# Two-layer vision tower on one core: first loads on two queues, two more products in three rounded passes, and a new order of steps

## The chip, the cores and the metric

The kernel runs on one core of a Trainium2 chip. The core has five engines that run their own instruction lists and meet at semaphores: TensorE (PE in the profile; its weight loads are PEld), VectorE (DVE), ScalarE (ACT), GpSimd (POOL) and SyncE (SP), which here only issues DMAs. The metric is the device time of one execution in microseconds: the median of several runs, and, for everything read in detail, one profiled execution.

## What is computed

32 images of 96 x 96 x 3 become 1152 tokens of 256 features, and go through five residual blocks. Cut to what matters:

```
h = patches(x) @ W_proj.T + b_proj + pos_emb                     # 36 tokens an image, patch 768 -> 256
n = layernorm(h)                                                 # L0 attention, linear, causal, 16 heads of 16
q, k, v = elu(n@Wq.T+bq)+1, elu(n@Wk.T+bk)+1, n@Wv.T+bv
h = h + (q . cumsum(k v^T)) / max(q . cumsum(k), 1e-6) @ Wo.T + bo
n = layernorm(h)                                                 # L0 ffn: base product plus gated LoRA
h = h + n@base_w.T + base_b + 2 * sum_e softmax(n@router_w.T+router_b)_e (n@lora_A) @ lora_B[e]
n = layernorm(h)                                                 # L1 attention: softmax, causal within an image
h = h + softmax(mask((n@Qw)(n@Kw).T / 16)) @ (n@Vw)
n = layernorm(h)                                                 # L1 ffn: mix with the token before
h = h + sigmoid(xr@W_r.T) * (relu(xk@W_k.T)**2 @ W_v.T)
```

## The kernel before, in words

The 1152 tokens are nine tiles of 128. The first attention works in 11 units of up to three images (108 tokens), taken in six groups: unit 0 alone, then pairs. Every step of every tile, unit or group is a small function, and five strings (`PE_ORDER`, `ACT_ORDER`, `DVE_ORDER`, `POOL_ORDER`, and the code of SP in its own order) write out which step each engine does when. A word such as `ffn:3` is step ffn of tile 3; on PE the digits behind `@` are the PSUM banks that it takes. Each engine does its list strictly in order, so a step that waits holds up everything behind it on that engine. Nothing is scheduled at run time.

The steps that the change and the prediction touch, by their names in the strings:

- Start. SP loads the projection's weights and tile 0's x in three pieces each (L305 to L309), then tile 1's x, the position rows and so on. ScalarE rounds a piece to the 32-bit rounded format (`first`, `xh`, giving the high part), and VectorE or GpSimd subtract it from the original for the low part (`first`, `xl`). PE's `tok:i` is tile i's projection: 18 rounded passes, three for each of the six 128-deep slices (`product3`, L488): high x high, high x low, low x high.
- Position rows: a DMA on ScalarE's queue repeats the table of 36 rows five times into `posrep` in DRAM, SP reads rows from there into `h`, GpSimd adds the projection's bias (`pb`, L405), and VectorE's `hF:i` adds the projection.
- Normalization n of tile i: VectorE `st`, `mv`; GpSimd `rs` (power -0.5); ScalarE `xa` applies it; PE `tr` turns the tile; ScalarE `ch`, `c1`, `c2`, `c3` copy it to SBUF. For the first normalization `ch` gives the high part and VectorE's `cl` the low part, since keys, queries and values (`k`, `q`, `v`) are three-pass products.
- `bias` on VectorE prepares vectors once `vecs` has landed. `ka`, `kf`, `cm`, `qa`, `qf`, `sp` make features, `S`, `mk`, `av`, `den`, `bc`, `an` the linear attention, `wo` its output product.
- `ffn:i` (L630) is the base, router and LoRA product of 272 columns, `vv:i` (L659) the second attention's values. Both are plain full-precision products (`product`, L494) of two instructions, which the profile shows as four records.
- `ga`, `sc`, `sm`, `ex`, `pt`, `pc`, `pv`, `h3` are the second attention, `xd`, `xr`, `xk`, `rk`, `kr`, `out`, `rv`, `o` the last block. `maskadd:i` on GpSimd builds tile i's additive mask.

Of the kernel before, what the change touches and what calls it, by code (L numbers as in the profile page):

```python
# [67 lines left out]
tr2:0@6 q:4.1@0 tr0:8@1 v:7@2 av:5@3 ffn:1@5 v:8@4 den:4@0 k:5.0@3 k:5.1@1 ga:0@6 vv:0@7 wo:4@2 zt:1@0 bc:4@3671
tr1:3@4 lo:1 ffn:2@0 S:6@2136 sc:0@7 q:5.0@5 q:5.1@4 tr1:4@1 v:9@2 av:6@3 S:7@6514 den:5@7 v:10@3 ffn:3@2 zt:2@5
tr2:1@6 pt:0@7 lo:2 ga:1@5 pv:0@6 vv:1@7 av:7@1 bc:5@4056 zt:3@7 wo:5@1 lo:3 tr2:2@7 sc:1@3 S:8@1045 tr3:0@6 ga:2@2  # L70
vv:2@7 pt:1@3 S:9@6012 tr1:5@7 av:8@4 pv:1@5 tr2:3@3 sc:2@7 wo:6@0 ga:3@6 vv:3@4 pt:2@3 av:9@1 S:10@2576 pv:2@4
ffn:4@3 tr3:1@0 sc:3@1 tr1:6@2 av:10@5 ffn:5@6 wo:7@7 pt:3@4 zt:4@0 ffn:6@1 pv:3@2 lo:4 wo:8@5 zt:5@4 tr3:2@0 rk:0@7
# [12 lines left out]
pc:1 c1:5 c2:3 ex:2 ea:3 ev:3 pc:2 xa3:1 xa1:6 c3:1 c1:6 le:4 ex:3 gt:4 pc:3 le:5 zc:4 gt:5 le:6 xa3:2 gt:6 zc:5 c3:2
xa1:7 kr:0 c1:7 xa2:4 zc:6 kr:1 xa3:3 c2:4 xa1:8 c3:3 le:7 xa2:5 c1:8 gt:7 ea:4 xa2:6 ev:4 zc:7 c2:5 c2:6 le:8 ea:5
gt:8 ea:6 ev:5 xa2:7 zc:8 c2:7 ex:4 ea:7 pc:4 ex:5 xa2:8 ev:6 pc:5 c2:8 ex:6 ex:7 ev:7 pc:6 xa3:4 ea:8 pc:7 xa3:5 ev:8
c3:4 c3:5 ex:8 kr:2 pc:8 xa3:6 kr:3 c3:6 xa3:7 kr:4 c3:7 xa3:8 kr:5 c3:8 kr:6 kr:7 kr:8
# [19 lines left out]
pb:3 pb:4 pb:5 rs0:2 qk:0.0 qk:0.1 rs0:3 pb:6 hb:2 hb:3 pb:7 pb:8 xl:4 maskadd:5 qk:1.0 qk:1.1 xl:5 rs0:4 maskadd:6
hb:4 xl:6 rs0:5 xl:7 maskadd:7 qk:2.0 rs1:0 hb:5 qk:2.1 hc:0 xl:8 maskadd:8 rs0:6 hb:6 qk:3.0 rs1:1 qk:3.1 rs1:2 hc:1
rs0:7 hc:2 hb:7 rs2:0 rs0:8 hb:8 qk:4.0 qk:4.1 rs1:3 hc:3 rs1:4 rs2:1 hc:4 qk:5.0 qk:5.1 rs2:2 rs3:0 rs1:5 rs2:3 xd:0  # L110
hc:5 rs3:1 rs1:6 hc:6 xd:1 rs3:2 rs1:7 xd:2 hc:7 rs2:4 rs3:3 rs1:8 rs2:5 o:0 hc:8 rs2:6 xd:3 o:1 rs2:7 rs2:8 rs3:4
rs3:5 xd:4 rs3:6 rs3:7 xd:5 xd:6 o:2 o:3 rs3:8 xd:7 o:4 xd:8 o:5 o:6 o:7
# [1057 lines left out]
```

## Time and profile before

| | us |
|---|---|
| median of 3 runs | 180.82 (180.7 to 182.84) |
| profiled execution | 179.51 |
| its span | 177.7 |
| PE, DVE, ACT, POOL busy | 164.8, 118.7, 103.7, 107.0 |

The profiled execution's own time is 1.8 us longer than its span, which runs from the first to the last recorded instruction. Busy times of the engines overlap in time. PE's instructions are pipelined, so the duration of one matmul is longer than the distance to the next; the distances, or the chain of waits, show what a product costs. A matmul of full precision appears as two records.

### The profile page before, as it was taken

Reading aid. Unit: us, or ns where it says so; the run is one execution under the profiler, and the core shown is the slowest. Engines: PE = TensorE matmul, PEld = TensorE weight load, DVE = VectorE, ACT = ScalarE, POOL = GpSimd, SP = SyncE. Lnnn points to the kernel's source line nnn. Section 1 sums busy time; section 2 is a strip of 40 time slices with the busy share of each in tenths; the row PEclk is TensorE's granted clock in tenths of the full one; section 3 lists DMA queues with packets and bytes.
Section 4 is the critical chain, followed back from the end, with each engine's and each line's share of the span. In section 5 each row is a group of like instructions: output and inputs, shape, how many; then the busy total and the mean of one; then the engine's idle time right before and its main releaser. Section 6 shows DMA issues by size and latency. Waiting matters only on the chain.

```text
span 177.7 us, 4558 instructions
## 1 busy us (share of the span) xinstructions
PE 164.8 (93%) x1612; PEld 143.7 (81%) x1612; DVE 118.7 (67%) x375; ACT 103.7 (58%) x298; POOL 107.0 (60%) x239
## 2 busy tenths in 40 slices
PE   1558889999999999999999999999999999999992
PEld 0448879798988898788888787988988999999981
DVE  5536439678699878788778868956772646565722
ACT  4526366894566476577658457245586668473540
POOL 6778698988887568463363237144589323468421
PEclk9999999999999999999999999999999999999998
...
DMA packets 9824, 10.66 MB, mean 60 GB/s; under 512 B 1925, under 2 KB 8773, under 8 KB 9797
## 3 DMA queue, kind: packets, MB, share of 16 engines
...
q8 instruction: 13, 0.21, 0.5%
...
q14 instruction: 9, 0.07, 0.1%
...
## 4 chain that ended last, share of the span: by engine, by line
PE 84%; SPq 3%; POOL 3%; DMA 3%; issue 2%; DVE 1%; ACT 1%; ACTq 0%; POOLq 0%; DVEq 0%
PE bank L496 39%; PE bank L491 23%; PE bank L607 5%; PE bank L566 5%; PE bank L532 5%; DMA h<-posrep 3%; PE bank L647 2%; PE bank L593 2%; SPq L307 2%; POOL h L408 1%; PE bank L581 1%; PE bank L679 1%; POOL x_lo L412 1%; SPq L309 1%; PE bank L641 1%
## 5 line engine op out<-in xcount | busy, mean ns | idle before, releaser
L419 POOL TENSOR_SCALAR ln_ve<-ln_mv 128x1 f32<-128x1 f32 x36 | 8.4, 233 | 37.4 <-DVE ln_mv L963 35.7
L773 ACT ACTIVATE ln_xn<-h,ln_nb,ln_rs 128x256 f32<-128x256 f32 x36 | 21.5, 597 | 10.3 <-POOL ln_nb L425 10.1
L1021 DVE TENSOR_TENSOR S<-bank,mask 108x432 f32<-108x432 f32 (+1 forms) x44 | 23.3, 583 | 1.8 <-PE bank L566 1.4
L422 POOL TENSOR_TENSOR ln_rs<-ln_ve,mhalf 128x1 f32<-128x1 f32 x36 | 20.9, 581 | 3.0
L491 PE MATMUL bank<-wp_hi,x_hi 128*128 128x256 f32 x48 | 16.0, 332 | 3.0 <-DVE x_lo L945 2.3
L491 PE MATMUL bank<-wp_hi,x_lo 128*128 128x256 f32 x48 | 15.2, 316 | 0.0
L491 PE MATMUL bank<-wp_lo,x_hi 128*128 128x256 f32 x48 | 15.1, 315 | 0.0
L957 DVE BATCH_NORM_STATS2 ln_st<-h 128x6 f32<-128x256 f32 x36 | 14.7, 419 | 0.3
L491 PEld LDWEIGHTS bank<-wp_hi,x_hi 128*128 128x128 f32 x48 | 10.7, 222 | 4.5 <-DVE x_lo L945 2.6
L532 PE MATMUL bank<-ident,ln_xn 128*128 128x128 f32 x72 | 13.8, 280 | 0.0
L412 POOL TENSOR_TENSOR x_lo<-xT,x_hi 128x768 fp32r<-128x768 f32 x7 | 12.8, 1834 | 0.0
L425 POOL TENSOR_SCALAR ln_nb<-ln_mv,ln_rs 128x1 f32<-128x1 f32 x36 | 10.3, 285 | 3.5
L723 ACT ACTIVATE x_hi<-xT 128x768 fp32r<-128x768 f32 (+1 forms) x11 | 8.0, 725 | 7.6 <-DMA xT<-in_x_dram 7.6
L1109 DVE SCALAR_TENSOR_TENSOR xr<-xd,rm,kx 128x128 f32<-128x128 f32 x18 | 6.4, 397 | 8.4 <-POOL xd L459 5.4
L532 PEld LDWEIGHTS bank<-ident,ln_xn 128*128 128x128 f32 x72 | 8.8, 142 | 2.9 <-issue 1.3
L491 PEld LDWEIGHTS bank<-wp_lo,x_hi 128*128 128x128 f32 x48 | 10.8, 225 | 0.0
L491 PEld LDWEIGHTS bank<-wp_hi,x_lo 128*128 128x128 f32 x48 | 10.7, 224 | 0.0
L566 PE MATMUL bank<-qs,kx 32*108 32x216 f32 (+1 forms) x176 | 10.7, 357 | 0.0
L607 PE MATMUL bank<-S,vpad 108*32 108x108 f32 (+1 forms) x352 | 10.2, 256 | 0.0
L401 POOL TENSOR_SCALAR_AFFINE_SELECT maskadd<-maskadd 128x144 f32<-128x144 f32 (+9 forms) x25 | 8.0, 319 | 3.6
L815 ACT ACTIVATE qs<-qT,parity 128x216 f32<-128x216 f32 (+2 forms) x24 | 9.1, 443 | 1.5 <-DVE qT L988 1.5
L496 PE MATMUL bank<-wcat,xn1T 128*128 128x272 f32 x36 | 9.9, 398 | 0.0
...
## 6 DMA issues: line engine op xcount, KB each, us to landing
xT<-in_x_dram SPq DMA_DIRECT2D x8, 384.0 KB, 6.0
out_dram<-o_sb SPq DMA_DIRECT2D x9, 128.0 KB, 1.7
...
h<-posrep SPq DMA_DIRECT2D x1, 512.0 KB, 7.1
xT<-in_x_dram SPq DMA_DIRECT2D x3, 128.0 KB, 4.2
h<-posrep SPq DMA_DIRECT2D x1, 384.0 KB, 7.9
...
h<-posrep SPq DMA_DIRECT2D x2, 128.0 KB, 4.7
```

The costliest lines, as they stand in the source:

```text
L412: nc.gpsimd.tensor_tensor(x_lo[:, i % 2, :, :], xT[:, i % NX, :, :], x_hi[:, i % 2, :, :].bitcast(F32), ALU.subtract).then_inc(s["x_lo_poo ...
L422: nc.gpsimd.tensor_tensor(L.rs[:, i:i + 1], L.ve[:, i:i + 1], mhalf[:, :], ALU.pow).then_inc(L.rstd_done, 1)
L425: nc.gpsimd.tensor_scalar(L.nb[:, i:i + 1], L.mv[:, i, 0:1], L.rs[:, i:i + 1], -1.0, ALU.mult, ALU.mult).then_inc(L.rstd_done, 1)
L491: ins = nc.tensor.matmul(out_ap, lhs, rhs, start=(n == 0), stop=(n == len(terms) - 1))
L496: ins = nc.tensor.matmul(out_ap, lhs, rhs, start=(n == 0), stop=(n == len(pairs) - 1))
L532: ins = nc.tensor.transpose(o[:, k * P:(k + 1) * P], L.xn[:, i % 2, k * P:(k + 1) * P], ident[:, :])
L566: ins = nc.tensor.matmul(o[j][0:t, f * 2 * t:(f + 1) * 2 * t].rearrange("p (e t) -> p e t", e=2), kx[32 * j:32 * j + 32, f, 1 + UO[u]:1 + ...
L607: ins = nc.tensor.matmul(o[32 * j:32 * j + 32, f * t:(f + 1) * t], vpad[0:t, u % 3, 4 * f + j, 32 * e:32 * e + 32], S[0:t, u % 2, j, 2 * f ...
L773: nc.scalar.activation(L.xn[:, i % 2, :], h[:, i, :], ACT.Identity, bias=L.nb[:, i:i + 1], scale=L.rs[:, i:i + 1]).then_inc(L.xn_done, 1)
L815: ins = nc.scalar.activation(qs[:, g % 2, f, e, 0:w], qT[:, g % 2, f, 0:w], ACT.Copy, scale=parity[:, e:e + 1])
L957: nc.vector.bn_stats(ln[n].st[:, i, :], h[:, i, :]).then_inc(ln[n].stats_done, 1)
L1021: nc.vector.tensor_tensor(S[0:t, u % 2, j, :, 0:t], bank[BANK[f"S:{u}"][j]][0:t, 0:4 * t].rearrange("p (h t) -> p h t", h=4), mask01[0:t, ...
```

## The change

- The three weight pieces go to ScalarE's queue (its first three instructions); SP issues the pieces of x.
- The position table and the bias row are loaded into the later output buffers, added there once by GpSimd (`table`), and repeated by a DMA from there into `posrep`. The nine `pb` steps are gone. On SP, x1, Wk and Wq now stand ahead of this write, and the position rows, x3, the vectors and all else behind it.
- `ffn` becomes a three-pass product: ScalarE's `chi` and VectorE's `clo` split the weights, `c1` now writes the high part and VectorE's new `d1` the low part.
- `vv` becomes a three-pass product: `vwh` and `vwl` split the weights into the place of the projection's split weights, ScalarE's new `e2` and VectorE's new `d2` split tile i into the place of the projection's split x. Both wait until all nine `tok` are done. `c2` still writes the unrounded copy for the scores.
- Only three masks are kept; masks 3 to 8 wait until the mask three before has been used.
- All four strings are new.

On SP, the stretch behind tile 0's loads. Before, from the last piece of x (names: `S` is the staging place of weights, `h` the residual, `vecs` the vectors):

```order
L309 DMA xT<-in_x_dram 128x256
L295 DMA rows<-in_L_tok_b_proj_dram 128x256
L282 DMA xT<-in_x_dram 128x768
L301 DMA h<-posrep 128x256 [waits pos_repeated] x2
L316 DMA vecs<-in_L_attn_bq_dram 128x2x1
L316 DMA vecs<-in_L_attn_bk_dram 128x2x1
L316 DMA vecs<-in_L_ffn_mu_r_dram 128x2x1
L316 DMA vecs<-in_L_ffn_mu_k_dram 128x2x1
L291 DMA S<-in_L_attn_Wk_dram 128x2x256
```

and in the change:

```order
L304 DMA S<-in_L_attn_Wq_dram 128x2x256
L332 DMA posrep<-o_sb 36x5x256 [waits table_ready]
L295 DMA xT<-in_x_dram 128x768
L304 DMA S<-in_L_attn_Wv_dram 128x2x256
L314 DMA h<-posrep 128x256 [waits pos_repeated] x2
L295 DMA xT<-in_x_dram 128x768 [waits x_lo_ready]
L342 DMA vecs<-in_L_attn_bq_dram 128x2x1
L342 DMA vecs<-in_L_attn_bk_dram 128x2x1
L342 DMA vecs<-in_L_ffn_mu_r_dram 128x2x1
L342 DMA vecs<-in_L_ffn_mu_k_dram 128x2x1
L308 DMA rows<-in_L_attn_bv_dram 128x256
```

The vectors moved from ahead of Wk to behind two waits, one for the table and one for its copy in DRAM.

On VectorE, from the end of `bias` (the steps on `vecs`) to the first low part of the normalized tiles. Before:

```order
L937 TENSOR_SCALAR bq<-vecs 128x2
L941 TENSOR_REDUCE parity<-headmask 128x2
L925 TENSOR_TENSOR L_attn_Wk_lo<-S,L_attn_Wk_hi 128x512
L925 TENSOR_TENSOR L_attn_Wq_lo<-S,L_attn_Wq_hi 128x512
L951 TENSOR_TENSOR h<-bank,h 128x256 x2
L957 BN_STATS ln_st<-h 128x6
L925 TENSOR_TENSOR L_attn_Wv_lo<-S,L_attn_Wv_hi 128x512
L963 BN_AGGR ln_mv<-ln_st 128x2
L957 BN_STATS ln_st<-h 128x6
L963 BN_AGGR ln_mv<-ln_st 128x2
L969 TENSOR_TENSOR xn_lo<-bank,xn_hi 128x2x128 x2
```

and in the change:

```order
L979 TENSOR_SCALAR bq<-vecs 128x2
L983 TENSOR_REDUCE parity<-headmask 128x2 [waits headmask_ready,bias_ready]
L993 TENSOR_TENSOR h<-bank,h 128x256 [waits pos_loaded,tok_mm]
L993 TENSOR_TENSOR h<-bank,h 128x256 [waits tok_mm]
L999 BN_STATS ln_st<-h 128x6 [waits hF_ready] x2
L1005 BN_AGGR ln_mv<-ln_st 128x2 [waits ln0_stats_done] x2
L993 TENSOR_TENSOR h<-bank,h 128x256 [waits later_pos_loaded,tok_mm]
L999 BN_STATS ln_st<-h 128x6 [waits hF_ready]
L993 TENSOR_TENSOR h<-bank,h 128x256 [waits tok_mm]
L1005 BN_AGGR ln_mv<-ln_st 128x2 [waits ln0_stats_done]
L999 BN_STATS ln_st<-h 128x6 [waits hF_ready]
L1011 TENSOR_TENSOR xn_lo<-bank,xn_hi 128x2x128 [waits ln0_xnT_ready]
```

The splits of Wk, Wq and Wv moved ahead of `bias`, and the additions of tiles 2 and 3, with a wait for the later positions, ahead of the first low part.

On PE, around the first ffn product. Before:

```order
L491 MATMUL bank<-L_attn_Wv_hi,xn_lo 108x256
L496 MATMUL bank<-wcat,xn1T 128x272 x2
L566 MATMUL bank<-qs,kx 108x216 x8
L491 MATMUL bank<-wp_hi,x_hi 128x256
L491 MATMUL bank<-wp_lo,x_hi 128x256
```

and in the change:

```order
L555 MATMUL bank<-ident,ln_xn 128x128 x4
L514 MATMUL bank<-wcat_hi,xn_hi 128x272
L514 MATMUL bank<-wcat_lo,xn_hi 128x272
L514 MATMUL bank<-wcat_hi,xn_lo 128x272
L514 MATMUL bank<-wcat_hi,xn_hi 128x272
L514 MATMUL bank<-wcat_lo,xn_hi 128x272
L514 MATMUL bank<-wcat_hi,xn_lo 128x272
L514 MATMUL bank<-wp_hi,x_hi 128x256
```

Two full-precision instructions became six rounded ones.

The diff, cut to its core:

```diff
 PE_ORDER = """
-spread:@0 tok:0@1 tok:1@2 tok:2@3 tr0:0@4 tr0:1@5 k:0.0@6 k:0.1@7 tok:3@0 q:0.0@1 q:0.1@2 v:0@4 v:1@5 gm:@6 den:0@3
+spread:@0 tok:0@1 tok:1@2 tok:2@3 tok:3@4 tr0:0@5 tr0:1@6 k:0.0@7 k:0.1@0 q:0.0@1 tr0:2@2 q:0.1@3 v:0@4 k:1.0@5
...
 DVE_ORDER = """
-zeros: first:0 first:1 first:2 xl:1 bias: wl:0 wl:1 hF:0 hF:1 st0:0 wl:2 mv0:0 st0:1 mv0:1 cl:0 cl:1 kf:0.0 cm:0.0
+zeros: first:0 first:1 first:2 xl:1 wl:0 wl:1 wl:2 bias: hF:0 hF:1 st0:0 st0:1 mv0:0 mv0:1 hF:2 st0:2 hF:3 mv0:2 st0:3
+cl:0 mv0:3 cl:1 clo: kf:0.0 cm:0.0 cl:2 qf:0.0 vp:0 qf:0.1 kf:0.1 cm:0.1 kf:1.0 cm:1.0 kf:1.1 vp:1 qf:1.0 fl:0 cm:1.1
...
-        xn1T = sb("xn1T", [P, 2, KT, P])
+        xn1_hi, xn1_lo = [sb(n, [P, 2, KT, P], F32R) for n in ("xn1_hi", "xn1_lo")]
+        xn2_hi, xn2_lo = x_hi[:, :, 0:KT, :], x_lo[:, :, 0:KT, :]
+        vw_hi, vw_lo = wp_hi[:, 0:KT, :], wp_lo[:, 0:KT, :]
...
+            load_x0(0)
+            sp.dma_start(postab, a["L0_tok_pos_emb"]).then_inc(s["table_loaded"], 16)
+            v = a["L0_tok_b_proj"].rearrange("(o n) -> o n", o=1)
+            sp.dma_start(bproj, v.to_broadcast([NTOK, E])).then_inc(s["table_loaded"], 16)
+            load_x0(1)
+            load_x0(2)
             load_x(1)
+            load_w(SPLIT[0], w_raw[SPLIT[0]], w_loaded[SPLIT[0]])
+            load_w(SPLIT[1], w_raw[SPLIT[1]], w_loaded[SPLIT[1]])
+            sp.wait_ge(s["table_ready"], 1)
+            sp.dma_start(posrep.rearrange("(o r) e -> r o e", o=5),
+                         postab.rearrange("r (o e) -> r o e", o=1).to_broadcast([NTOK, 5, E])
+                         ).then_inc(s["pos_repeated"], 16)
+            load_x(2)
+            load_w(SPLIT[2], w_raw[SPLIT[2]], w_loaded[SPLIT[2]])
             load_pos(0, 0, "pos_loaded")
             load_pos(1, 1, "pos_loaded")
+            load_next_x(3)
...
+            def table_step():
+                pool.wait_ge(s["table_loaded"], 32)
+                nc.gpsimd.tensor_tensor(postab, postab, bproj, ALU.add).then_inc(s["table_ready"], 1)
...
-                product(o[:, 0:NCAT], [(xn1T[:, i % 2, k, :], wcat[:, k, :]) for k in range(KT)]
-                        ).then_inc(s["ffn_mm"], 1)
+                product3(o[:, 0:NCAT], [((xn1_hi[:, i % 2, k, :], xn1_lo[:, i % 2, k, :]),
+                                         (wcat_hi[:, k, :], wcat_lo[:, k, :])) for k in range(KT)]
+                         ).then_inc(s["ffn_mm"], 1)
...
-                product(o[:, 0:E], [(xn2T[:, k, i * P:(i + 1) * P], wT["L1_attn_Vw"][:, k, :]) for k in range(KT)]
-                        ).then_inc(s["v1_mm"], 1)
+                product3(o[:, 0:E], [((xn2_hi[:, i % 2, k, :], xn2_lo[:, i % 2, k, :]), (vw_hi[:, k, :], vw_lo[:, k, :]))
+                                     for k in range(KT)]).then_inc(s["v1_mm"], 1)
...
+            for p in range(PIECES):
+                c = slice(p * CP, (p + 1) * CP)
+                nc.scalar.dma_start(wp_raw[:, c, :], a["L0_tok_W_proj"].rearrange("(c p) e -> p c e", p=P)[:, c, :]
+                                    ).then_inc(wp_loaded[p], 16)
...
+            def xn1_lo_step(i):
+                dve.wait_ge(ln[1].xnT_ready, i + 1)
+                if i >= 2:
+                    dve.wait_ge(s["ffn_mm"], i - 1)
+                nc.vector.tensor_tensor(xn1_lo[:, i % 2, :, :],
+                                        bank[BANK[f"tr1:{i}"][0]][:, 0:KT * P].rearrange("p (k t) -> p k t", k=KT),
+                                        xn1_hi[:, i % 2, :, :].bitcast(F32), ALU.subtract
+                                        ).then_inc(s["xn1_lo_ready"], 1)
```

## Rows read from the trace of the kernel before

**Rows 1.** The page: busy us (share) xinstructions; slices of the span in tenths

```profile
PE 164.8 (93%) x1612; PEld 143.7 (81%) x1612; DVE 118.7 (67%) x375; ACT 103.7 (58%) x298; POOL 107.0 (60%) x239
PE   1558889999999999999999999999999999999992
PEclk9999999999999999999999999999999999999998
```

**Rows 2.** Timeline of PE: start us, duration us, line, operation, count, idle before

```profile
13.81 0.58 PE L491 MATMUL bank<-wp_hi,x_hi 128*128 128x256 f32 x1 [2.34 <-DVE x_lo L945]
...
18.52 0.58 PE L491 MATMUL bank<-wp_hi,x_hi 128*128 128x256 f32 x1 [0.51 <-POOL x_lo L412]
...
23.91 0.32 PE L491 MATMUL bank<-xn_hi,L_attn_Wk_hi 128*128 128x108 f32 x1 [0.63 <-DVE xn_lo L969]
...
25.30 0.34 PE L491 MATMUL bank<-wp_hi,x_hi 128*128 128x256 f32 x1
...
27.52 0.21 PE L491 MATMUL bank<-xn_hi,L_attn_Wq_hi 128*128 128x108 f32 x1
```

**Rows 3.** Chain of waits: start us, length us, where the chain is

```profile
65.43 0.87 PE bank L496 x4
66.30 0.71 PE bank L491 x6
67.00 0.92 PE bank L496 x4
...
172.41 0.38 ACT kact L884
```

**Rows 4.** Timeline of VectorE in the start, columns as in rows 2

```profile
13.69 0.84 DVE L932 TENSOR_SCALAR bk<-vecs 128x2 f32<-128x2 f32 x1
...
14.75 0.16 DVE L941 TENSOR_REDUCE parity<-headmask 128x2 f32<-128x8 f32 x1
...
18.05 0.42 DVE L951 TENSOR_TENSOR h<-bank,h 128x256 f32<-128x256 f32 x1 [1.59 <-PE bank L491]
...
18.73 0.67 DVE L925 TENSOR_TENSOR L_attn_Wv_lo<-S,L_attn_Wv_hi 128x512 fp32r<-128x512 f32 x1
```

**Rows 5.** Groups by line and shape: count | busy us, mean ns | idle before, releaser

```profile
L969 DVE TENSOR_TENSOR xn_lo<-bank,xn_hi 128x256 fp32r<-128x256 f32 x9 | 3.7, 418 | 4.2 <-ACT xn_hi L723 4.2
...
L723 ACT ACTIVATE xn_hi<-bank 128x256 fp32r<-128x256 f32 x9 | 3.3, 379 | 3.9 <-PE bank L532 3.9
...
L412 POOL TENSOR_TENSOR x_lo<-xT,x_hi 128x768 fp32r<-128x768 f32 x7 | 12.8, 1834 | 0.0
...
L408 POOL TENSOR_TENSOR h<-h,rows 128x256 f32<-128x256 f32 x9 | 7.2, 822 | 0.2 <-DMA h<-posrep 0.2
```

**Rows 6.** Busy time by stretch: PE, PEld, DVE, ACT, POOL, clock, DMA

```profile
50.00:60.00 10.00, 9.88 (x133) 8.37 (x133) 9.69 (x22) 5.21 (x13) 8.25 (x15) 1.00 0.01 2
```

**Rows 7.** Timeline of SP, columns as in rows 2; L307 weights, L316 vectors

```profile
0.79 0.43 SPq L307 DMA_DIRECT2D S<-in_L_tok_W_proj_dram  x1
...
2.88 2.13 SPq L307 DMA_DIRECT2D S<-in_L_tok_W_proj_dram  x1
...
7.46 0.91 SPq L316 DMA_DIRECT2D vecs<-in_L_attn_bq_dram  x1
...
9.44 0.47 SPq L316 DMA_DIRECT2D vecs<-in_L_ffn_mu_k_dram  x1
```

**Rows 8.** DMA issues: count, KB each, median us from issue to landing

```profile
xT<-in_x_dram SPq DMA_DIRECT2D x8, 384.0 KB, 6.0
out_dram<-o_sb SPq DMA_DIRECT2D x9, 128.0 KB, 1.7
...
h<-posrep SPq DMA_DIRECT2D x1, 512.0 KB, 7.1
...
rows<-in_L_tok_b_proj_dram SPq DMA_DIRECT2D x1, 128.0 KB, 5.0
...
vecs<-in_L_ffn_mu_k_dram SPq DMA_DIRECT2D x1, 1.0 KB, 3.5
```

More of the change, by code:

```diff
@@ L68 @@
[L68 to L72, printed above, removed]
@@ new lines @@
+k:1.1@6 q:1.0@7 v:1@2 v:2@1 den:0@4 q:1.1@3 tr0:3@0 gm:@5 bc:0@6274 v:3@1 den:1@3 S:0@0246 tok:4@7 bc:1@3502 av:0@4
+tok:5@6 tr0:4@7 S:1@0235 k:2.0@4 k:2.1@1 q:2.0@6 q:2.1@7 av:1@0 tok:6@2 tr0:5@3 S:2@5416 den:2@0 wo:0@7 k:3.0@2
+k:3.1@3 tok:7@4 bc:2@5016 av:2@2 q:3.0@7 S:3@4301 tr1:0@5 wo:1@6 q:3.1@2 tr0:6@3 tr0:7@4 ffn:0@7 tok:8@5 k:4.0@0
+k:4.1@1 den:3@3 zt:0@4 av:3@6 lo:0 bc:3@2543 tr1:1@0 wo:2@6 v:4@7 ffn:1@0 S:4@2345 v:5@1 tr2:0@6 q:4.0@7 q:4.1@2
+ga:0@3 zt:1@4 av:4@5 tr0:8@6 lo:1 sc:0@7 S:5@3142 k:5.0@5 k:5.1@0 pt:0@6 den:4@7 tr1:2@1 q:5.0@3 av:5@2 v:6@4
@@ L77 @@
+tr1:8@7 tr3:3@2 rk:0@1 lo:7 ffn:8@4 pt:5@3 tr2:6@5 out:0@0 ga:6@2 tr3:4@7 pv:5@1 zt:8@0 sc:6@3 vv:6@5 lo:8 rk:1@2
+pt:6@6 tr2:7@7 rk:2@0 out:1@1 ga:7@3 tr2:8@5 out:2@4 ga:8@2 sc:7@0 pv:6@1 sc:8@3 pt:7@7 tr3:5@6 vv:7@4 vv:8@5 pt:8@2
+rk:3@0 pv:7@1 pv:8@7 out:3@3 tr3:6@6 rk:4@4 rk:5@5 out:4@2 tr3:7@0 tr3:8@1 rk:6@7 out:5@6 out:6@3 rk:7@4 rk:8@2
+out:7@5 out:8@0
 """
 ACT_ORDER = """
-spread: first:0 first:1 first:2 xh:1 wh:0 wh:1 xh:2 wh:2 xh:3 xa0:0 xa0:1 ch:0 ch:1 ka:0.0 lora2: ka:0.1 qa:0.0 qa:0.1
@@ L85 @@
[L85 to L88, printed above, removed]
+spread: first:0 first:1 first:2 xh:1 wh:0 wh:1 wh:2 xh:2 xh:3 xa0:0 xa0:1 ch:0 ch:1 lora2: chi: xa0:2 ka:0.0 xa0:3
@@ L108 @@
[L108 to L112, printed above, removed]
+ident: heads: mask: maskadd:0 table: maskadd:1 maskadd:2 xl:2 xl:3 rs0:0 rs0:1 hb:0 hb:1 rs0:2 rs0:3 hb:2 hb:3 qk:0.0
@@ L166, in vit_tower_kernel @@
         ident = sb("ident", [P, P])
-        rows = sb("rows", [P, 4 * E + NE])
-        bproj, bv, bo, baseb = [rows[:, k * E:(k + 1) * E] for k in range(4)]
-        routb = rows[:, 4 * E:4 * E + NE]
+        rows = sb("rows", [P, 3 * E + NE])
+        bv, bo, baseb = [rows[:, k * E:(k + 1) * E] for k in range(3)]
+        routb = rows[:, 3 * E:3 * E + NE]
         vecs = sb("vecs", [P, 4 * KT])
@@ L223, in vit_tower_kernel @@
         o_sb = sb("o_sb", [P, 2, E])
+        postab, bproj = o_sb[0:NTOK, 0, :], o_sb[0:NTOK, 1, :]
         class LN:
@@ L386, in maskadd_step @@
             def maskadd_step(i):
-                m, first = maskadd[:, i, :], i * P - TAIL
+                m, first = maskadd[:, i % 3, :], i * P - TAIL
+                if i >= 3:
+                    pool.wait_ge(s["nmax_ready"], i - 2)
                 link(nc.gpsimd.memset(m, 0.0))
@@ L403, in maskadd_step @@
                 ins.then_inc(s["maskadd_ready"], 1)
-            def pos_step(i):
-                pool.wait_ge(s["pos_loaded" if i < 2 else "later_pos_loaded"], 32)
-                pool.wait_ge(s["bproj_loaded"], 16)
-                nc.gpsimd.tensor_tensor(h[:, i, :], h[:, i, :], bproj, ALU.add).then_inc(s["pos_ready"], 1)
             def x_lo_step(i):
@@ L742, in spread_step, with cat_step, vw_step, xn2_hi_step @@
                      ).then_inc(s["spread_ready"], 1)
+            def cat_step():
+                act.wait_ge(s["cat_loaded"], 16)
+                copy(wcat_hi[:, :, :], wcat).then_inc(s["cat_hi_ready"], 1)
+            def vw_step():
+                act.wait_ge(w_loaded["L1_attn_Vw"], 16)
+                act.wait_ge(s["tok_mm"], NT)
+                copy(vw_hi, wT["L1_attn_Vw"][:, :, :]).then_inc(s["vw_hi_ready"], 1)
+            def xn2_hi_step(i):
+                act.wait_ge(ln[2].turned, i + 1)
+                act.wait_ge(s["tok_mm"], NT)
+                if i >= 2:
+                    act.wait_ge(s["v1_mm"], i - 1)
+                copy(xn2_hi[:, i % 2, :, :], bank[BANK[f"tr2:{i}"][0]][:, 0:KT * P].rearrange("p (k t) -> p k t", k=KT)
+                     ).then_inc(s["xn2_hi_ready"], 1)
             def lora_step():
@@ L891, in rk_step @@
                                      ).then_inc(s["kact_ready"], 1)
[L893 removed]
+            run({"first": first_step, "wh": w_hi_step, "spread": spread_step, "lora2": lora_step, "vwh": vw_step, "e2": xn2_hi_step, "chi": cat_step, "gcp": g_step,
                  "wvhalf": wv_step, "xh": x_hi_step, "xa0": apply_step(0), "xa1": apply_step(1), "xa2": apply_step(2),
```

128 lines of the change are left out of this document (72 added, 56 removed).

## The prediction

> **What bounds the kernel now.** Read the page's busy line and its slices first [rows 1]: TensorE (PE) is busy 93% of the span, and its row of slices shows where it is not: a thin start, and the last slice. In between it stands at 8 or 9, while VectorE and GpSimd are busy for 67% and 60% of the span. So the kernel has three stretches: a start set by loads and by the first normalization, a dense stretch in which a microsecond of PE work is a microsecond of time, and a short tail. Next comes PE's own timeline [rows 2]: tile 1's projection starts at 13.81, tile 2's at 18.52; its 18 passes end where the transposes start, about 22.5, at 0.21 us each. The first keys start at 23.91, and from there PE works on until 172.41, where the chain of waits leaves it [rows 3]. Tile 3's projection, 18 passes, stands behind the keys: 25.30 to 27.52, or 2.22 us. By pitch that is 256 columns at 1.2 GHz in the first case and near 2.4 GHz in the second, though the page's clock row shows 9 in all slices but the last.
>
> Why the keys start at 23.91 is read backwards: the addition on VectorE that finishes tile 1's projection (hF:1) started at 18.05 [rows 4], as soon as the projection was done, and 5.86 us of statistics, GpSimd's power, normalization, transposition and splitting follow. The position rows and the vectors were there earlier, so they cost nothing before.
>
> **The three-pass products (ffn and vv).** Three neighbours in the chain give the prices at the higher clock [rows 3]: a full-precision product of 256 columns (wo, four records) 0.87, the six rounded passes of a values step (v) 0.71, the full-precision ffn product of 272 columns 0.92. In three passes the ffn product is 0.71 x 272/256 = 0.755, so 0.165 saved, nine times: 1.5 us. The vv product has wo's shape and becomes v's: 0.87 - 0.71 = 0.16, nine times: 1.4 us. With tile 3's rate instead (2.22/18 x 6 = 0.74 per six) the two give 2.4; if the wider ffn passes cost no more than v's, 3.3. I take 2.9, all of it in the dense stretch, because the rows are PE's path itself.
>
> **What they cost elsewhere.** Eighteen subtractions on VectorE like the one of the first normalization, 0.418 each, or 7.5 us, nine copies on ScalarE at 0.379, or 3.4 us, and four single splits of weights [rows 5]. GpSimd loses nine position additions at 0.822 (7.4 us) and gets one back. VectorE has 119 of 178 us in use [rows 1], cover enough in the mean; but between 50 and 60 us it is busy 9.69 of 10 [rows 6], and the new d1 stands on a tile's path between copy and ffn product. From below nothing, since PE has other tiles' work; from above all nine d1, 9 x 0.418 = 3.8. I take 0.3, near the lower end, because only one stretch is that full. If the cover is gone, ffn of the first tiles is late. Masks 3 to 8 move from GpSimd's start to places behind waits for the second softmax's minimum, with later normalizations queued behind them; GpSimd has 40% of the span free, so I cost that at nothing. The operands in retired places add no wait that I find: the last projection tile stands ahead of the first vv by rows of the order.
>
> **The start.** With the weight pieces on ScalarE's queue, SP reaches x1 and Wk, Wq early. An issue takes 0.43 to 0.47 with 0.05 between [rows 7], so SP has done eight at 0.79 + 8 x 0.5 = 4.8 (6.4 if one stalls 2.13 like the third weight piece). Then it waits: the table is added on GpSimd only when bproj has landed. Issued third, at 1.8, with the 5.0 that bproj took [rows 8], that is 6.8; the addition, 0.82, ends at 7.6. Now posrep is written, and SP stops again until that has landed, with pos, x3, vecs, rows, later pos, cat and lora all queued behind it. No row shows this write; a store of 128 KB into a quiet queue took 1.7, the 512 KB from posrep into a full one 7.1 [rows 8]. I take 4.0, between them, as some 0.9 MB (x1, Wk, Wq) stand ahead: landed at 11.6. Two pos issues and x3 end at 13.1, the last vector's issue starts 2.0 later (7.46 to 9.44 [rows 7]), and it lands 3.5 after that [rows 8], at 18.5.
>
> In the new order VectorE does bias ahead of hF:0. Bias takes 13.69 to 14.91 = 1.2 [rows 4], hF:0 another 0.34: hF:1 at 20.0. From there to the keys 5.86 as before, less the 0.67 of a weight split that no longer stands in between: 25.2. A second path runs to the same place: hF:2 and hF:3 now stand ahead of cl:0 and need the later positions. Their second issue starts near 18.0 (four rows of 0.5 and one position issue behind the vectors) and lands 5.0 to 7.1 later [rows 8], at 23.0 to 25.1; five small steps (18.05 to 18.73 is two of them [rows 4], so 1.7) and cl:0, 0.42, give the keys at 25.1 to 27.2. I take the nearer end, because at 18 us the queue has had longer to drain. Tile 3 needs x3: issued at 12.6, landed at 18.6 by the 6.0 of an x [rows 8]; a copy, GpSimd's split of 1.83 [rows 5] and 2.22 of passes end by 24. The paths meet: keys at 25.4 (23.1 with a write of 1.7, 28.5 with 7.1).
>
> Before, the same point of work (keys next, four tiles projected) is 23.91 + 2.22 = 26.1. So the start gains 0.7, ends +3.0 and -2.4. The faster first tile itself is worth nothing: PE would only wait longer for tr0:0. On the loads the Trainium skill's page DMA: Bandwidth & Descriptors (Issuing engines are not separate DMA queues) says that two issuing engines share the same 16 DMA engines and save issue time alone. By it nothing beyond issue time can come, which is how I counted; a sum that took two queues as double bandwidth would have the keys where the first rival has them.
>
> **The tail** keeps its last steps (rk:8, out:7, out:8): 5.3 us from 172.41 to the end, unchanged.
>
> **Sum** against the profiled execution, 179.51 us around a span of 177.7: -2.9 + 0.3 - 0.7 = -3.3, or 176.2. The median of the three runs, 180.82, lies 0.7% above that execution; in its scale 180.82 - 3.3 = **177.5 us**.
>
> **The rivals.**
> - *The start is early* (0.23). The write of posrep lands in about 2 us, and all behind it follows: keys at 23.1. For it: 1.7 for a store. Against it: 0.9 MB ahead in the queue. Start 3.0, products 2.9, nothing lost: -5.9, or 174.9.
> - *The products' gain is given back* (0.10). d1 and d2 make ffn and vv wait: -0.7 - 2.9 + 3.8 = 0.2, or 181.0. For it: the 9.69 of 10. Against it: PE has neighbours' work ready all through the dense stretch.
> - *The clock stays low longer* (0.05). With new gaps between tiles 1, 2 and 3 the passes of tile 3 also run at 0.21: 18 x 0.21 = 3.8 in place of 2.22, so +1.6: 179.1. Rows 2 show the lower level outlasting two projections with gaps around them. The Trainium skill's page TensorE: Matmul & The Clock Gate (Part 1) has the low clock as the default that sustained work releases; by that rule new gaps count against the change, and the trace agrees as far as the 0.21 of tile 2 goes.
> - *SP's new wait makes it slower* (0.07). One mechanism: the write of posrep behind the loads, and everything behind it on SP. Above 4.0 each microsecond of its landing is one of the keys. The gain of 3.3 is used up at 7.3; at 9.5 the time is 180.82 + 2.2 = 183.0. For it: 7.1 was measured in a full queue. Against it: at 7.6 us less has been queued than at the time of that row.
>
> **How the numbers follow.** The forecast (0.55) covers keys at 24 to 27 and products of 2.4 to 3.3: 175.7 to 179.6. About 2% is what a measurement of this kernel can tell from no change: faster means under 177.2, slower over 184.4. Half the forecast (0.27) and the first rival (0.23) lie under: 0.50. The other half, the second and third rivals and part of the last (0.04) lie within: 0.47. The rest, 0.03, is a landing above 11. The range takes in the forecast, the early start down to 173, and the given-back gain at 181.
>
> **What the profile would show.** Six records of about 0.12 us in place of four in ffn and vv. SP idle for posrep between some 8 and 12. The bias step on VectorE near 18.5, with hF:0 right behind it, and keys near 25.4 with no projection of tile 3 after them. If keys come before 24 the write was quick; if ffn records follow waits for VectorE's d1, cover was lacking. ScalarE waits for lora and cat ahead of its first feature step; I cost that at nothing, since PE has the other keys, q and tr0:2 to do first, and a gap there would make the start wrong. New gaps of PE past 60 us would make me wrong in the dense stretch.

## The result and the profile after

The changed kernel takes 182.44 us (median) against 179.70 of the kernel before on the same chip: a ratio of **1.0132, 95% interval 1.0098 to 1.0165**. It is 1.3% slower, where I had forecast 1.8% faster. The profiled execution took 182.81 us, with a span of 181.0 against 177.7. Ratios are over undisturbed runs (two of the changed kernel's 20 are left out, one of them of 268.4 us at a mean granted clock of 0.576), and so are not quite the quotients of the medians.

The page of the changed kernel, the lines that answer to [rows 1]: busy time, then PE's busy share and its granted clock in 40 slices of 4.5 us.

```profile
PE 165.7 (92%) x1648; PEld 148.1 (82%) x1648; DVE 123.4 (68%) x395; ACT 107.5 (59%) x309; POOL 101.7 (56%) x231
...
PE   1695839999999999999999999999999999999992
...
PEclk9997885599999999999999999999999999999998
```

PE is a little busier than before (165.7 us, 164.8 before), although its products got cheaper: waiting alone cannot do that, some of its work got longer. The clock row says where: slices 4 to 8 stand at 7, 8, 8, 5, 5, and in the last two of them, 27 to 36 us, the row of busy shares says 9. Busy time by stretch (PE, PEld, DVE, ACT, POOL, granted clock, DMA) gives the size:

```profile
10.00:20.00 10.00, 8.14 (x46) 7.93 (x46) 5.14 (x18) 2.54 (x4) 5.42 (x7) 0.83 0.72 179
20.00:30.00 10.00, 6.56 (x38) 5.89 (x38) 4.08 (x11) 4.56 (x10) 7.26 (x15) 0.81 1.09 358
30.00:40.00 10.00, 10.00 (x72) 9.73 (x72) 5.82 (x18) 6.46 (x20) 1.49 (x3) 0.68 0.09 34
40.00:50.00 10.00, 10.00 (x146) 8.64 (x144) 5.45 (x14) 6.74 (x20) 5.98 (x7) 1.00 0.28 81
```

From 30 to 40 PE is busy for the whole 10.00 us and gets 72 instructions done; in the next 10 us, 146, many of them smaller ones. PE's timeline (start, duration, line, operation, idle before) has the two edges of that stretch; it answers to [rows 2]:

```profile
22.95 0.44 PE L555 MATMUL bank<-ident,ln_xn 128*128 128x128 f32 x2 [0.87 <-ACT ln_xn L815]
25.97 0.36 PE L514 MATMUL bank<-xn_hi,L_attn_Wk_hi 128*128 128x108 f32 x1 [2.58 <-DVE xn_lo L1011]
26.12 0.42 PE L514 MATMUL bank<-xn_lo,L_attn_Wk_hi 128*128 128x108 f32 x1
26.34 0.42 PE L514 MATMUL bank<-xn_hi,L_attn_Wk_lo 128*128 128x108 f32 x1
...
36.12 0.39 PE L514 MATMUL bank<-xn_lo,L_attn_Wq_hi 128*128 128x216 f32 x1
36.33 0.29 PE L514 MATMUL bank<-xn_hi,L_attn_Wq_lo 128*128 128x216 f32 x1
36.46 0.28 PE L514 MATMUL bank<-L_attn_Wv_hi,xn_hi 128*108 128x256 f32 x1
```

PE idles 0.87 us ahead of the second transpose and 2.58 ahead of the first keys. Behind them passes start every 0.21 us up to 36.2 and every 0.12 from there: the levels of 1.2 and 2.4 GHz. In the kernel before, the passes of the keys stand 0.11 apart from the second on:

```profile
24.07 0.28 PE L491 MATMUL bank<-xn_lo,L_attn_Wk_hi 128*128 128x108 f32 x1
24.18 0.27 PE L491 MATMUL bank<-xn_hi,L_attn_Wk_lo 128*128 128x108 f32 x1
```

Why the keys stand at 25.97 is read on VectorE (it answers to [rows 4]) and in the chain of waits:

```profile
16.77 0.87 DVE L974 TENSOR_SCALAR bk<-vecs 128x2 f32<-128x2 f32 x1 [3.11 <-DMA vecs<-in_L_ffn_mu_k_dram]
...
18.11 0.76 DVE L993 TENSOR_TENSOR h<-bank,h 128x256 f32<-128x256 f32 x2
...
23.92 0.42 DVE L993 TENSOR_TENSOR h<-bank,h 128x256 f32<-128x256 f32 x1 [4.18 <-DMA h<-posrep]
...
25.50 0.41 DVE L1011 TENSOR_TENSOR xn_lo<-bank,xn_hi 128x256 fp32r<-128x256 f32 x1
```

```profile
6.54 3.61 DMA posrep<-o_sb
...
15.93 7.89 DMA h<-posrep
...
140.29 0.74 PE bank L514 x6
...
144.97 0.71 PE bank L514 x6
```

The write of posrep took 3.61, the later positions landed 7.89 after their issue, at 23.8, and cl:0 stood behind them. The last two lines are an ffn product and a six-pass product of 256 columns, at 0.74 and 0.71: these prices came out as worked out from [rows 3].

### The profile page after: what moved, and what is told of

Same layout as the page of the kernel before. It is cut to its first block, busy times and chain, and to the rows that moved or that the text cites. A ratio compares the mean times of both kernels' runs of the same rounds, so it can differ in the third digit from the quotient of the medians.

```text
span 181.0 us, 4653 instructions
## 1 busy us (share of the span) xinstructions
PE 165.7 (92%) x1648; PEld 148.1 (82%) x1648; DVE 123.4 (68%) x395; ACT 107.5 (59%) x309; POOL 101.7 (56%) x231
## 4 chain that ended last, share of the span: by engine, by line
PE 79%; DMA 6%; POOL 4%; SPq 3%; DVE 2%; issue 2%; ACT 1%; ACTq 0%; POOLq 0%; DVEq 0%
PE bank L514 30%; PE bank L519 27%; PE bank L630 5%; PE bank L589 5%; PE bank L555 5%; DMA h<-posrep 4%; PE bank L671 2%; DMA posrep<-o_sb 2%; PE bank L616 2%; PE bank L703 1%; PE bank L604 1%; SPq L342 1%; SPq L308 1%; PE bank L665 1%; DVE ln_st L999 1%
## 5 line engine op out<-in xcount | busy, mean ns | idle before, releaser
L514 PE MATMUL bank<-wp_hi,x_hi 128*128 128x256 f32 x66 | 21.0, 318 | 1.9 <-POOL x_lo L435 1.9
L514 PE MATMUL bank<-wp_lo,x_hi 128*128 128x256 f32 x66 | 19.7, 299 | 0.0
L514 PE MATMUL bank<-wp_hi,x_lo 128*128 128x256 f32 x66 | 19.7, 298 | 0.0
L514 PEld LDWEIGHTS bank<-wp_hi,x_hi 128*128 128x128 f32 x66 | 13.8, 209 | 2.7 <-POOL x_lo L435 2.1
L467 POOL TENSOR_TENSOR qk<-qT,kcum 128x216 f32<-128x216 f32 (+2 forms) x12 | 7.2, 606 | 13.7 <-DVE qT L1060 8.8
L514 PEld LDWEIGHTS bank<-wp_hi,x_lo 128*128 128x128 f32 x66 | 13.7, 208 | 0.0
L514 PEld LDWEIGHTS bank<-wp_lo,x_hi 128*128 128x128 f32 x66 | 13.6, 207 | 0.1
L514 PE MATMUL bank<-xn_hi,L_attn_Wk_hi 128*128 128x216 f32 (+2 forms) x24 | 7.9, 330 | 2.8 <-DVE xn_lo L1011 2.8
L489 POOL TENSOR_TENSOR o_sb<-rt,h 128x256 f32<-128x256 f32 x8 | 5.8, 735 | 8.1 <-DVE rt L1190 8.1
L630 PE MATMUL bank<-S,vpad 108*32 108x108 f32 (+1 forms) x352 | 10.2, 256 | 0.0
L519 PE MATMUL bank<-L_ffn_W_v_T,kact 128*128 128x256 f32 x36 | 9.4, 384 | 0.6 <-ACT kact L932 0.6
```

The lines of the kernel that those rows point to most:

```text
L514: ins = nc.tensor.matmul(out_ap, lhs, rhs, start=(n == 0), stop=(n == len(terms) - 1))
L519: ins = nc.tensor.matmul(out_ap, lhs, rhs, start=(n == 0), stop=(n == len(pairs) - 1))
L630: ins = nc.tensor.matmul(o[32 * j:32 * j + 32, f * t:(f + 1) * t], vpad[0:t, u % 3, 4 * f + j, 32 * e:32 * e + 32], S[0:t, u % 2, j, 2 * f ...
```

## The experiments

My theory after the result: the loss is the clock, which falls while PE waits for the keys and stays at 1.2 GHz for 10 us in a stretch where PE is the bound. The rivals: the late keys and positions are the loss themselves; the products are worth nothing; or VectorE and ScalarE could not feed a faster PE there.

**Filling PE's gaps.** A step of passes that nobody reads is put into the order of PE, between tiles 1 and 2, between the two transposes and ahead of the keys:

```diff
+fill_step: n x matmul(bank 7, wp_hi[:, 0, 0:P], wp_hi[:, 0, :])
-... tok:1@2 tok:2@3 tok:3@4 tr0:0@5 tr0:1@6 k:0.0@7
+... tok:1@2 fill:0.15@7 tok:2@3 tok:3@4 tr0:0@5 fill:1.7@7 tr0:1@6 fill:2.22@7 k:0.0@7
```

> The changed kernel (182.4) with extra passes of 256 columns on TensorE, their result overwritten unread, in the three gaps of its start: 15 between the projections of tiles 1 and 2 (gap of 2.0), 7 between the first two transposes (0.87), 22 ahead of the first keys (2.58). Theory: the granted clock falls in these gaps and stays at 1.2 GHz until 36 us; about 48 passes from 26.1 to 36.2 take 0.213 each in place of about 0.111, so 4.9 of the loss. Then the passes from 26 on take about 0.11 from the start and the time is 182.4 - 4.9 = 177.5. Rival A, the late positions and the late keys themselves are the loss: keys still near 26, nothing changes, 182.4. Rival B, the fillers are in the way of the projections: keys later by up to 2, 184.4. Rival C, the dense stretch cannot use the clock there, because VectorE and ScalarE feed it: passes are fast but gaps take their place, 180 to 182.

Measured: 177.70 us, ratio 0.9902 [0.9883, 0.9922]. The kernel with 44 more instructions is 4.7 us faster than the changed kernel by the medians, 4.1 by the ratios. The keys started at 26.33, later than in the changed kernel, so late keys as such are not the loss, and the granted clock was 1.00 in every stretch up to 160 us.

> As the kernel with fillers, but only the last two gaps are filled (7 and 22 passes), not the one ahead of tile 2's projection. Theory as there: the clock was back at its higher level by 19.2 in the changed kernel, so the fall that lasts comes from the last two gaps alone: 177.5, the same as with all three filled. Variant: the gap ahead of tile 2 counts too, and the clock is still low for a part of 26 to 36: 179 to 181. Rival A (the late keys themselves): 182.4.

Measured: 178.06, ratio 0.9915 [0.9897, 0.9933]. Leaving the gap ahead of tile 2 open costs 0.1% by the ratios and 0.2% by the medians, within the intervals: no gain of filling it is shown.

**Which of the two gaps.** One filler each:

```diff
 first:  tr0:0@5 tr0:1@6 fill:2.22@7 k:0.0@7
 second: tr0:0@5 fill:1.7@7 tr0:1@6 k:0.0@7
```

> The changed kernel (182.4) with the 22 filler passes ahead of the first keys alone; the gap of 0.87 ahead of the second transpose stays open. If the gap of 2.58 is what lowers the clock: passes at 0.11 behind the keys, 178, as with both gaps filled. If 0.87 is enough: 182, or between them where the clock comes back during the fillers.

> The changed kernel (182.4) with the 7 filler passes ahead of the second transpose alone; the gap of 2.58 ahead of the keys stays open. If that gap is what lowers the clock: 182.4, passes at 0.213 behind the keys for 10 us. If it takes both gaps: 178.

Measured: **177.41** with the keys' gap filled, ratio 0.9863 [0.9813, 0.9912]; 179.74 with the other, the median of its twelve runs, 0.997 of the kernel before beside it (180.22). The first, its busy time by stretch and PE's timeline around the filler (x22):

```profile
20.00:30.00 10.00, 7.78 (x66) 7.55 (x67) 5.21 (x16) 6.38 (x17) 7.04 (x16) 1.00 1.10 355
30.00:40.00 10.00, 10.00 (x123) 8.78 (x123) 7.35 (x21) 8.82 (x26) 4.06 (x5) 1.00 0.25 83
```

```profile
15.13 0.39 PE L514 MATMUL bank<-wp_hi,x_hi 128*128 128x256 f32 x1 [1.98 <-POOL x_lo L435]
15.35 0.28 PE L514 MATMUL bank<-wp_lo,x_hi 128*128 128x256 f32 x1
15.47 0.28 PE L514 MATMUL bank<-wp_hi,x_lo 128*128 128x256 f32 x1
...
22.66 0.44 PE L561 MATMUL bank<-ident,ln_xn 128*128 128x128 f32 x2 [0.87 <-ACT ln_xn L821]
22.85 2.88 PE L551 MATMUL bank<-wp_hi 128*128 128x256 f32 x22
25.57 0.21 PE L514 MATMUL bank<-xn_hi,L_attn_Wk_hi 128*128 128x108 f32 x1
25.62 0.27 PE L514 MATMUL bank<-xn_lo,L_attn_Wk_hi 128*128 128x108 f32 x1
```

The same 10 us from 30 to 40 now hold 123 instructions, and the clock is 1.00, with the gap of 0.87 still open. In this execution the passes behind the gap of 1.98 ahead of tile 2 stand 0.12 apart too, where those of the changed kernel fell to 0.21 behind 1.86; one pair of executions could owe the difference to that. Two things speak against it. All six runs have a mean granted clock of 0.987 to 0.998, against 0.958 to 0.972 in the changed kernel's (all but the one of 268.4). And in a kernel below, with the last two gaps filled and full-precision products, the clock did fall ahead of tile 2 and come back in tile 3's projection, as in the changed kernel, and stayed up behind the fillers:

```profile
10.00:20.00 10.00, 7.46 (x50) 7.26 (x50) 5.28 (x18) 2.61 (x4) 5.23 (x6) 0.84 0.73 166
20.00:30.00 10.00, 9.62 (x81) 9.21 (x80) 4.70 (x15) 5.72 (x16) 7.56 (x17) 0.99 1.10 359
```

The second has the gap ahead of the keys:

```profile
21.74 1.07 PE L551 MATMUL bank<-wp_hi 128*128 128x256 f32 x7
22.85 0.44 PE L561 MATMUL bank<-ident,ln_xn 128*128 128x128 f32 x2
24.89 0.32 PE L514 MATMUL bank<-xn_hi,L_attn_Wk_hi 128*128 128x108 f32 x1 [1.61 <-DVE xn_lo L1017]
25.05 0.27 PE L514 MATMUL bank<-xn_lo,L_attn_Wk_hi 128*128 128x108 f32 x1
...
25.88 0.42 PE L514 MATMUL bank<-xn_hi,L_attn_Wk_lo 128*128 128x108 f32 x1
26.09 0.42 PE L514 MATMUL bank<-xn_hi,L_attn_Wk_hi 128*128 128x108 f32 x1
```

Here the keys begin at 0.11 a pass and fall to 0.21 at 25.9: the clock fell after the idle time, with the engine working again. My expectation of 182.4 was a miss as a number. Its 12 runs lie between 176.85, at a mean granted clock of 1.000, and 182.38, at 0.968: with that gap open, the same program falls on either side. In the profiled execution that gap was also shorter (1.61, and 2.58 in the changed kernel), so this run does not tell what the gap of 0.87 adds.

**The keys earlier.** cl:0 and cl:1 ahead of hF:2 on VectorE:

```diff
-mv0:1 hF:2 st0:2 hF:3 mv0:2 st0:3 cl:0 mv0:3 cl:1 clo:
+mv0:1 cl:0 cl:1 hF:2 st0:2 hF:3 mv0:2 st0:3 mv0:3 clo:
```

> The changed kernel (182.4) with VectorE's splits cl:0 and cl:1 ahead of hF:2, so that the first keys no longer stand behind the later positions. Keys near 23.6 in place of 25.97 by every theory. Clock theory: the gap of 2.58 shrinks to about 0.2, the clock stays up or rises soon, and the gain is more than the 2.4 of the keys: 2.4 + 4.9 = 7.3 at most, 175.1; if the clock falls all the same in the gap of 0.87, 180.0. Rival A (late keys alone): 182.4 - 2.4 = 180.0 with the passes still at 0.213 until the same time. Rival C (what comes after the keys is fed by the engines that wait for the later positions): 182.

Measured: 180.07, ratio 0.9997 [0.9959, 1.0035]. The keys start at 23.77, 2.2 earlier, and that is all that came back: ahead of them PE had idled 1.55 and 0.87, and its passes stayed at 0.21 until 32.8. The number alone decides nothing here, since late keys alone had also been put at 180.0; the pitch shows that the clock had fallen.

> The changed kernel with the early splits cl:0 and cl:1 (180.07 so) and fillers in the two gaps that are left ahead of the keys: 12 passes ahead of the first transpose (gap 1.55) and 7 ahead of the second (0.87); their result is overwritten unread. Clock theory: keys near 23.8 and the clock at 2.4 GHz all through 24 to 34: its share, about 40 passes from 23.8 to 32.8 at 0.213 in place of 0.111, or 4 us, comes back: 180.07 - 4 = 176. Rival: the gap then opens behind the first keys, since the later positions land at 24, and the clock falls there: 180.

Measured: 180.49, ratio 1.0046 [1.0005, 1.0087]: my number was missed by 4.5, and the rival was right. PE's timeline shows where the gap went:

```profile
23.75 0.32 PE L514 MATMUL bank<-xn_hi,L_attn_Wk_hi 128*128 128x108 f32 x1 [0.29 <-DVE xn_lo L1017]
23.91 0.27 PE L514 MATMUL bank<-xn_lo,L_attn_Wk_hi 128*128 128x108 f32 x1
...
28.20 0.41 PE L561 MATMUL bank<-ident,ln_xn 128*128 128x128 f32 x2 [2.23 <-ACT ln_xn L821]
...
28.76 0.42 PE L514 MATMUL bank<-xn_hi,L_attn_Wq_hi 128*128 128x108 f32 x1
```

Fast keys are through before the later positions have made the third transpose possible; PE waits 2.23, and the passes from 28.8 to 32.0 take 0.21.

**The positions earlier.** On SP the later positions go ahead of the vectors and rows; bias goes behind cl:1, the first additions of bo (hb) on GpSimd behind rs0:3.

```diff
 load_next_x(3)
+load_pos(2, 8, "later_pos_loaded")
+load_pos(3, 7, "later_pos_loaded")
 ... vecs, rows
-load_pos(2, 8, "later_pos_loaded")
-load_pos(3, 7, "later_pos_loaded")
-wl:2 bias: hF:0 ... mv0:3 cl:1 clo:
+wl:2 hF:0 ... mv0:3 cl:1 bias: clo:
```

> The changed kernel (182.4) with the later positions ahead of the vectors and rows on SP, the bias step on VectorE behind cl:1, and the first position additions of bo on GpSimd behind the third and fourth normalization. Without the wait for the vectors hF:0 starts near 13.8 and not 18.1, the keys near 22 and not 25.97. Clock theory: TensorE's gaps from tile 3's projection to the keys come to about 1 us in sum, the clock stays at 2.4 GHz, 182.4 - 4.0 - 4.9 = 173.5; if the late bias starves the first features and the clock falls again: 178. Rival A (late keys alone): 178.4 with the passes still at 0.213 for 10 us. Rival (later work bounds the start): 182.

Measured: 178.69, ratio 0.9952 [0.9912, 0.9992]. The start did as expected (hF:0 at 13.43, keys at 22.85), the clock did not, and the time stayed 5.2 above my number:

```profile
22.85 0.32 PE L514 MATMUL bank<-xn_hi,L_attn_Wk_hi 128*128 128x108 f32 x1 [0.87 <-DVE xn_lo L1011]
...
26.13 0.41 PE L555 MATMUL bank<-ident,ln_xn 128*128 128x128 f32 x2 [1.07 <-ACT ln_xn L815]
...
26.70 0.42 PE L514 MATMUL bank<-xn_hi,L_attn_Wq_hi 128*128 128x108 f32 x1
```

ScalarE had waited 2.07 for lora ahead of the third tile's normalization; the passes from 26.7 to 29.9 took 0.21. By its number alone (178.7) the run fits two of the recorded outcomes, late keys alone (178.4) and a second fall of the clock (178); late keys alone meant 0.21 for 10 us behind the keys, and here the keys run at 0.11. So the gaps were closed with real work, without fillers:

```diff
-PE: tok:3 tr0:0 tr0:1 k:0.0 k:0.1 q:0.0 tr0:2
+PE: tr0:0 tok:3 k:0.0 k:0.1 tr0:1 q:0.0 tr0:2
-VectorE: hF:2 st0:2 hF:3 mv0:2 st0:3 cl:0 mv0:3 cl:1 bias: clo:
+VectorE: hF:2 st0:2 mv0:2 cl:0 bias: hF:3 st0:3 mv0:3 cl:1 ... cl:3 clo:
-ScalarE: ch:0 ch:1 lora2: chi: xa0:2 ka:0.0 xa0:3
+ScalarE: ch:0 ka:0.0 xa0:2 ch:1 xa0:3 ... gcp: lora2: chi:
```

> The kernel with the later positions first (178.69, in whose trace two gaps of 0.87 and 1.07 stood around the first keys and the passes from 26.7 to 30 took 0.213), with its start rewritten so that TensorE has real work in both gaps: tile 3's projection behind the first transpose and not ahead of it, the second transpose behind the first keys; on VectorE cl:0 and the bias step ahead of hF:3; on ScalarE the steps for lora and cat behind the first features; no fillers. Clock theory: keys near 21.6 in place of 22.85 and no gap up to the third transpose; 1.2 from the keys, 1.0 from the gap, some 15 passes at 0.11 in place of 0.213, 1.6: 178.69 - 3.8 = 174.9. If the clock plays no part: 178.69 - 2.2 = 176.5. If a new wait opens behind the keys (the bias, late vectors): 178.

Measured: **176.62, ratio 0.9797 [0.9737, 0.9856]**: the lowest median of all, ahead of both kernels (its interval overlaps with that of the kernel with the keys' gap filled, 0.9813 to 0.9912), though 1.7 behind its forecast. The number sits at the 176.5 recorded for a clock that plays no part, so it does not speak for the clock by itself. In its profiled execution (177.75, the longest of the six) the chain of waits runs over GpSimd's split of tile 3's x, which stands ahead of the first normalization, so that the first transpose came after 2.46 of idle time; and the clock fell there:

```profile
20.25 0.64 PE L555 MATMUL bank<-ident,ln_xn 128*128 128x128 f32 x2 [2.46 <-ACT ln_xn L815]
...
24.20 0.21 PE L514 MATMUL bank<-xn_hi,L_attn_Wk_hi 128*128 128x108 f32 x1
...
40.79 0.67 PE L616 MATMUL bank<-rden,spread 32*128 32x54 f32 x16 [0.75 <-DVE S L1093]
```

From the chain of waits, and from VectorE's timeline:

```profile
16.39 1.83 POOL x_lo L435
```

```profile
21.81 0.43 DVE L1011 TENSOR_TENSOR xn_lo<-bank,xn_hi 128x256 fp32r<-128x256 f32 x1 [2.66 <-ACT xn_hi L748]
```

The passes of tile 3's projection behind the gap take 0.21 up to 23.7, then the keys (24.20, forecast 21.6) and what follows 0.11. The keys' low part was done at 22.24, and PE went from the projection to the keys without a pause: the low clock held the keys up here, by an estimate from the pitch 14 x 0.09 = 1.3 us. New is a wait of 0.75 for VectorE's masks at 40.8; I have not followed it further.

**The products.** Both products as full-precision products of the high parts, once in the changed kernel, once with the two last gaps filled:

```diff
-product3(o, [((xn1_hi, xn1_lo), (wcat_hi, wcat_lo)) ...])
+product(o, [(xn1_hi.bitcast(F32), wcat_hi.bitcast(F32)) ...])
 (the same for vv)
```

> The changed kernel (182.4) with ffn and vv as full-precision products of the high parts again (the low parts are left out of these two products; all splits and subtractions stay). If the three-pass products are worth the 2.9 of my sum, the time goes up to 185.3, more where some fall in the stretch at 1.2 GHz. Rival B, that their gain is given back by the waits for the low parts: 182.4 within 0.5. If they cost: below 182.

> The kernel with the last two gaps filled (178.06) and ffn and vv as full-precision products of the high parts (low parts left out there; all splits and subtractions stay). Here no stretch at 1.2 GHz distorts the comparison. By the sum's price for the products: 178.06 + 2.9 = 181.0. If the gain is partly given back in the dense stretch: 179 to 180.5; fully: 178.1.

Measured: 183.94, ratio 1.0254 [1.0220, 1.0287], and 181.16, ratio 1.0084 [1.0049, 1.0119]. The first lies 1.5 above the changed kernel by the medians and 2.2 by the ratios, less than expected; in its profiled execution the passes at 0.21 end at 32.6 and not at 36.2, so the two kernels also differ by the clock. Without the distortion by the clock the three-pass products are worth 181.16 - 178.06 = **3.1 us** (3.0 by the ratios), with all splits and subtractions in both kernels; from the first keys to the last product PE takes 148.87 there and 145.92 in the kernel beside it, 2.95.

> The kernel before (its start, its loads, its orders) with the three-pass ffn and vv products alone: six rounded passes each, the 18 subtractions on VectorE and 9 copies on ScalarE put into its order where their operands are ready, four splits of weights, and a ring of four masks on GpSimd, because the parts need room. Theory: the product part is a gain by itself, and the loss of the whole change comes from the start: 179.9 - 2.9 + 0.3 = 177.3, with the clock as before. If the waits for the low parts give the gain back: 179.9. If the products only pay in an order written for them: over 180.

```diff
-ACT: gcp: ch:3 ... c2:0 le:1        DVE: ... fl:2 an:2 mk:3.1 ...
+ACT: gcp: chi: ch:3 ... vwh: c2:0 e2:0 le:1   DVE: ... d1:0 fl:2 an:2 mk:3.1 ...
```

Measured: 181.41, ratio 1.0113 [1.0043, 1.0184]: slower than before, a miss by 4. Its clock is not the reason: the keys start at 23.54 and run at 0.11. PE has holes later on:

```profile
80.00:100.00 20.00, 19.48 (x252) 16.72 (x251) 16.80 (x58) 14.38 (x48) 8.71 (x20) 1.00 0.01 2
100.00:120.00 20.00, 19.33 (x249) 16.22 (x249) 16.09 (x53) 10.30 (x31) 9.23 (x27) 1.00 0.01 2
120.00:140.00 20.00, 18.74 (x151) 16.73 (x150) 13.16 (x55) 13.63 (x46) 15.32 (x41) 1.00 0.02 7
```

Over 60 to 160 us PE misses 3.2 us (0.04 in the kernel before). Its longest waits there (total, times, longest):

```profile
PE bank L654 <- DVE z L1130: 0.9, 1, 0.9
PE bank L544 <- ACT ln_xn L803: 0.9, 2, 0.6
PE bank L508 <- DVE x_lo L1028: 0.4, 1, 0.4
```

Only the last is a wait for a new low part (d2), as are 0.3 more for d2 and 0.2 for d1; that the new steps push the other two back on VectorE and ScalarE is likely, but not shown. So products, splits and subtractions together can cost more than the products give. My placing of the steps was made by the times of the trace before and is only one of many, and the masks moved with it; what the best old order would give stays open.

## Why the prediction was wrong

**The step that failed** is the sum of the start. I had written that the first tile's earliness "is worth nothing: PE would only wait longer for tr0:0", and priced that wait at its own length. It has a second price: PE comes out of it at 1.2 GHz, and in the dense stretch that follows a microsecond of PE is a microsecond of time. The wait came ahead of tr0:1 and of the keys, 0.87 and 2.58 us, and not ahead of tr0:0. The clock stood at nothing in the sum. I had it as a rival, at a chance of 0.05, and sized it by the wrong rows: the 18 passes of tile 3's projection, +1.6. Those ran at 0.12 in the changed kernel; it was the keys, queries and values behind the next gap that ran at 0.21, for 10.2 us.

How the terms came out, from PE's timelines (first keys to the last product: 149.61 before, 150.91 after, 145.93 with the keys' gap filled):

| term | forecast | measured |
|---|---|---|
| three-pass products | -2.9 | -2.95 (148.87 against 145.92) |
| cost elsewhere, new order of the dense stretch | +0.3 | +1.5 (145.93 - (149.61 - 2.22 - 2.95)) |
| start (keys at 25.4; 25.97) | -0.7 | -0.2 |
| clock behind the gaps | 0 | +5.0 (150.91 - 145.93) |
| sum, against the spans | -3.3 | +3.3 (181.0 - 177.7) |

By the medians the clock is 182.44 - 177.41 = 5.0, by the ratios (1.0132 and 0.9863) 2.7% or 4.8 us. The forecast also stood on the three runs known then (180.82); on the median of 20, 179.70, the same sum gives 176.4.

- *Products*: right in price and mechanism. The rival by which d1 and d2 make ffn and vv wait is wrong for this order: with the keys' gap filled, PE is busy for all of 60 to 160 us. In the old order, with the steps put in by hand, the gain was given back, 0.9 of it in waits for d1 and d2.
- *Cost elsewhere*: five times too small, and not by the waits that I had priced. The 1.5 is what is left of the path when the other terms are taken off. Two gaps of it show: PE is busy 9.75 of 10 from 40 to 50 and 9.18 from 160 to 170 with the keys' gap filled, where the kernel before has 10.00 in both. The waits there are for the low part of later keys (0.25), a normalization on ScalarE (0.54) and an activation of the last block (0.28), none for d1 or d2. The rest stays open.
- *Start*: the write of posrep took 3.6 (4.0 forecast), the vectors landed at 16.8 (18.5), the later positions at 23.8 (23.0 to 25.1). The second path, over the later positions, ended last, not the first; I took its nearer end, and the keys came 0.6 later. That the landing fell into my range is luck: it was issued at 15.93 and not near 18.0, and took 7.89 and not 5.0 to 7.1, so that two errors cancelled, and the queue had not drained as I argued. SP's wait for posrep was as priced, and the rival that made it the loss is wrong, though its 183.0 lies nearest to the measured time: it needed a write of 9.5.
- *Clock*: first the rows: 2.58 us idle, then 0.81 and 0.68 granted in the two stretches from 20 to 40, against 1.00 in both with the gap filled. The Trainium skill's page TensorE: Matmul & The Clock Gate (Part 1: The HAM clock gate) has the low level as the default of an engine that idles. The traces agree as far as the 0.21 behind 2.58 us of idle time goes; the 0.12 behind 1.98 in another execution shows that a gap need not bring it. Of the first passes of a kernel the same section of the Trainium skill says that for modeling "the ramp penalty is <1% of a typical kernel span". The fall inside this kernel is not that ramp: it cost 5.0 of 181.0, 2.8%.
- What I had said would show me wrong did not include it: I named keys, waits and gaps, and not the clock row behind the keys, which shows the loss at a glance.
